# Graph layer with typed messages: the first two batches take turns by message type, and the split of the message planes is spread over more steps

### Which function is being tuned?

```
h = relu(layernorm(x))                      # x: 6250 x 128, float32
src_h = h[src]                              # 206250 edges, sorted by dst
for t in range(3):
    msg = relu(src_h @ W_e[t].T + b_e[t])
    msg = where(edge_type == t, msg, 0)
    parts.append(segment_sum(msg, dst, 6250))
agg = concat([relu(h)] + parts)             # 6250 x 512
for t in range(3):
    updated = where(node_type == t, agg @ W_n[t].T + b_n[t], updated)
out = x + updated + h
```

### What does the change do?

Products are numbered by `PART`, a list of (batch, type): type 0 of batch 0, type 0 of batch 1, type 1 of both, type 2 of both, and from batch 2 on type after type in each batch as before. The 6 builds of batch 1 stand between the first products of batch 0, those of batch 2 between the products of the sixth part, and later ones as before. The last chunk is split in step 11 (it was 8), with one or two chunks in a step. Each first product with a chunk of the planes (`FIRST_USE`) waits for its split; the products of batch 1 wait for no split of their own. What counts and adds by batch or type looks them up in `PART`.

```diff
@@ -113,14 +113,20 @@
 
     def group_at(s):
         return NS - 1 - s
+    PART = [(b, t) for t in range(T) for b in range(2)] + [(b, t) for b in range(2, BATCHES) for t in range(T)]
+    Q_OF = {part: q for q, part in enumerate(PART)}
     DENSE = [("build", k) for k in range(BG)]
-    for b in range(BATCHES):
-        for k in range(BP):
-            if b + 1 < BATCHES and k % 3 == 0 and k // 3 < BG:
+    for q, (b, t) in enumerate(PART):
+        for c in range(MC):
+            if q in (0, 5) and c < BG:
+                DENSE.append(("build", (1 + (q == 5)) * BG + c))
+            k = t * MC + c
+            if 2 <= b < BATCHES - 1 and k % 3 == 0 and k // 3 < BG:
                 DENSE.append(("build", (b + 1) * BG + k // 3))
-            DENSE.append(("prod", b * BP + k))
-
-    SPLIT = (-1, -1, -1, 0, 0, 1, 1, 2, 2, 3, 3, 4, 4, 5, 5, 6, 6, 7, 7, 8, 8)
+            DENSE.append(("prod", q * MC + c))
+
+    SPLIT = (-1, -1, -1, 0, 0, 1, 1, 2, 3, 3, 4, 5, 5, 6, 7, 7, 8, 9, 9, 10, 11)
+    FIRST_USE = {Q_OF[0, m // MC] * MC + m % MC: m for m in range(BP)}
 
     def splits_at(s):
         return [m for m in range(BP) if SPLIT[m] == s]
@@ -143,7 +149,7 @@
             room = left / (D1 + 1 - s) - done
             z = at
             while (z < len(DENSE) and (room >= size(DENSE[z]) / 2 or s == D1)
-                   and not (DENSE[z][0] == "prod" and DENSE[z][1] < BP and s < SPLIT[DENSE[z][1]] + 2)):
+                   and not (DENSE[z][0] == "prod" and DENSE[z][1] in FIRST_USE and s < SPLIT[FIRST_USE[DENSE[z][1]]] + 2)):
                 room -= size(DENSE[z])
                 z += 1
             hand[s], left, at = DENSE[at:z], left - done - sum(size(piece) for piece in DENSE[at:z]), z
@@ -166,7 +172,7 @@
     def plan(hand):
         at = {i: s for s in range(D0, D1 + 1) for kind, i in hand[s] if kind == "prod"}
         last = [at[q * MC + MC - 1] for q in range(NQ)]
-        wide_done = [last[w // BW * T + T - 1] + 2 for w in range(NW)]
+        wide_done = [last[Q_OF[w // BW, T - 1]] + 2 for w in range(NW)]
         ready = [max([s for s in range(NS) if touches(group_at(s), i)] + [wide_done[w] for w in range(NW) if wide_touches(w, i)])
                  for i in range(NB)]
         order = sorted(range(NB), key=lambda i: (ready[i], i))
@@ -218,7 +224,7 @@
     def wide_bases():
         base, at, moves, first, seen = int(reach_d(0)[0]), {}, {}, int(reach_d(0)[0]), 0
         for b in range(BATCHES):
-            s = LAST[b * T] + 2
+            s = LAST[Q_OF[b, 0]] + 2
             low, high = int(reach_d(b * BW)[0]), int(reach_d(b * BW + BW - 1)[1])
             while gone(first, s) and first < low:
                 first += 1
@@ -233,7 +239,8 @@
 
     BASE_S, MOVES_S = ring_bases()
     BASE_D, MOVES_D = wide_bases()
-    MOVED_AT = sorted([(s, "s", s) for s in MOVES_S] + [(LAST[b * T] + 2, "d", b) for b in MOVES_D])
+    assert not {0, 1} & set(MOVES_D)
+    MOVED_AT = sorted([(s, "s", s) for s in MOVES_S] + [(LAST[Q_OF[b, 0]] + 2, "d", b) for b in MOVES_D])
     ADD_S, ADD_D, THROUGH, MOVED = [], [], [], {}
     n = 0
     for s in range(STEPS):
@@ -242,9 +249,10 @@
             MOVED["s", s] = n
         for q in range(NQ):
             if LAST[q] + 2 == s:
-                if q % T == 0 and q // T in MOVES_D:
-                    n += len(MOVES_D[q // T][2]) + 1
-                    MOVED["d", q // T] = n
+                b, t = PART[q]
+                if t == 0 and b in MOVES_D:
+                    n += len(MOVES_D[b][2]) + 1
+                    MOVED["d", b] = n
                 n += BW
                 ADD_D.append(n)
         if s < NS:
@@ -258,7 +266,7 @@
         if any(touches(g, i) for g in range(NS)):
             out.append(("s", i - BASE_S[min(step, NS - 1)]))
         if any(wide_touches(w, i) for w in range(NW)):
-            out.append(("d", i - BASE_D[max(b for b in range(BATCHES) if b == 0 or LAST[b * T] + 2 <= step)]))
+            out.append(("d", i - BASE_D[max(b for b in range(BATCHES) if b == 0 or LAST[Q_OF[b, 0]] + 2 <= step)]))
         return out, max([wait] + [MOVED[m] for m in moved])
 
     def sums_of(s):
@@ -849,11 +857,11 @@
 
             def product(i):
                 q, c = divmod(i, MC)
-                t = q % T
+                t = PART[q][1]
                 if c == 0 and q >= 2:
                     pe.wait_ge(acc_add, ADD_D[q - 2])
-                if i < BP:
-                    pe.wait_ge(m_low, i + 1)
+                if i in FIRST_USE:
+                    pe.wait_ge(m_low, FIRST_USE[i] + 1)
                 pe.wait_ge(dig_ok, i + 1)
                 for e in range(MC):
                     m = pe.matmul(psQ[q % 2][0:BW * SL, 0:3 * D + 1], dig_f[:, slot_of(i), e, :],
@@ -1007,7 +1015,7 @@
             def counted(i):
                 q, k = divmod(i, BG)
                 if k == 0 and q >= 2:
-                    act.wait_ge(dig_ok, (q - 1) * BP)
+                    act.wait_ge(dig_ok, (Q_OF[q - 2, T - 1] + 1) * MC)
                 for p in UNITS[i % 3]:
                     m, n = bank_of(i, p), CUT[p + 1] - CUT[p]
                     a = k // 3 * SL + CUT[p]
@@ -1367,9 +1375,9 @@
                 add_to(ring_s[:, :, at_col(cols[g % 4], WG, LEFT + RING_S * P - WG)], psS[:, 0:T * WG].rearrange("p (t w) -> p t w", t=T), ADD_S[s])
 
             def dense_add(q):
-                b, t = divmod(q, T)
-                if t == 0:
-                    if b in MOVES_D:
+                b, t = PART[q]
+                if t == 0 or b < 2:
+                    if t == 0 and b in MOVES_D:
                         shift(ring["d"], MOVES_D[b], LAST[q] + 2, MOVED["d", b])
                     dve.load(dense_cols, col_d[0:1, b, :])
                 dve.wait_ge(d_turn, q + 1)
@@ -1379,8 +1387,8 @@
 
             def digits(p):
                 q, c = divmod(p, MC)
-                b, t = divmod(q, T)
-                if p % BP == 0:
+                b, t = PART[q]
+                if t == 0 and c == 0:
                     dve.wait_ge(d_count, BW * PIECES * (b + 1))
                 if SLOT_USER[p] is not None:
                     dve.wait_ge(d_prod, SLOT_USER[p] + 1)
@@ -1405,7 +1413,7 @@
                 dve.wait_ge(d_prod, (q + 1) * MC)
                 if q >= 2:
                     dve.wait_ge(d_turn, q - 1)
-                dve.tensor_scalar(seen[:, q:q + 1], psQ[q % 2][0:BW * SL, 3 * D:3 * D + 1], UNIT / LANE[q % T], None, ALU.mult)
+                dve.tensor_scalar(seen[:, q:q + 1], psQ[q % 2][0:BW * SL, 3 * D:3 * D + 1], UNIT / LANE[PART[q][1]], None, ALU.mult)
                 dve.tensor_reduce(slots[:, q % 2, :], psQ[q % 2][0:BW * SL, 0:3 * D].rearrange("p (v d) -> p d v", v=3),
                                   AX_X, ALU.add).then_inc(d_sum, 1)
```

### Where does the old version spend its time?

The page is one execution under the profiler, slowest core; times in us unless marked ns, Lnnn a source line. Parts: engine busy times, 40 slices in busy tenths (PEclk is TensorE's granted clock), DMA queues, the critical chain, the costliest instruction groups (busy, mean ns, idle before and its releaser), DMA issues.

```text
span 1396.9 us, 21276 instructions
## 1 busy us (share of the span) xinstructions
PE 1232.9 (88%) x7537; PEld 800.1 (57%) x7537; DVE 863.6 (62%) x2783; ACT 288.2 (21%) x565; POOL 846.6 (61%) x861
## 2 busy tenths in 40 slices
PE   6865788998898998989989889998999899988997
PEld 3543445655565565655656555666666565655665
DVE  6686965465665656575565755567557666666532
ACT  5863611111111111111111111111111111111100
POOL 3046866566666666666666566666566666666663
PEclk9986969999999999999999999999999999999998
DMA  9784321111211121212122112112121222221211
GB/s 240 247 235 123 98 57 48 48 46 51 54 50 50 50 57 50 56 46 56 43 56 56 48 50 54 49 50 51 50 52 48 55 52 53 53 53 50 52 50 40
DMA packets 91028, 95.22 MB, mean 68 GB/s; under 512 B 18054, under 2 KB 76093, under 8 KB 90922
## 3 DMA queue, kind: packets, MB, share of 16 engines
q0 software_dynamic: 26624, 54.58, 15.5%
q1 hardware_dynamic: 63820, 39.04, 9.9%
q10 hardware_dynamic: 478, 0.23, 0.1%
HBM read 77.74 MB, written 16.05 MB: 67 GB/s over the span
## 4 chain that ended last, share of the span: by engine, by line
PE 68%; DVE 14%; issue 8%; another core or an unknown queue 6%; SPq 2%; ACT 1%; DVEq 1%; DMA 1%; ACTq 0%
PE ps L859 39%; PE ps L824 11%; PE ps L845 7%; PE ps L882 5%; DVE arena L1257 4%; DVE lhot L1271 2%; DVE fields L1389 2%; PE ps L877 2%; PE ps L761 1%; DVE own L1432 1%; PE ps L866 1%; DVE fields L1417 1%; DVE jmid L1257 1%; DVE slots L1409 1%
## 5 line engine op out<-in xcount | busy, mean ns | idle before, releaser
L701 POOL DMA_INDIRECT rows<-message_table,idx x832 | 833.9, 1002 | 501.8 <-issue 218.1
L859 PE MATMUL ps<-mem,fields 128*128 128x385 bf16 x3822 | 726.0, 339 | 41.5 <-issue 35.3
L859 PEld LDWEIGHTS ps<-mem,fields 128*128 128x128 f16 x3822 | 381.1, 103 | 319.5 <-issue 101.4
L1015 ACT CAST arena<-ps 128x490 int16<-128x490 f32 (+2 forms) x364 | 195.8, 587 | 978.3 <-remote 486.8
L1389 DVE TENSOR_SCALAR fields<-arena 128x896 int16<-128x896 int16 x546 | 204.9, 404 | 201.4 <-PE ps L859 107.9
L824 PE MATMUL ps<-onehot,rows 128*128 128x27 f32 x1664 | 214.2, 268 | 48.2 <-DVE ring_s L1345 30.8
L824 PEld LDWEIGHTS ps<-onehot,rows 128*128 128x128 f32 x1664 | 215.9, 196 | 69.5 <-issue 60.5
L1257 DVE TENSOR_SCALAR arena<-iota_j,jkey,wkey 128x441 bf16<-128x441 f16 (+3 forms) x676 | 216.0, 384 | 5.7 <-PE ps L845 3.1
L845 PE MATMUL ps<-arena,lhot 128*128 128x294 bf16 (+8 forms) x1040 | 146.7, 278 | 12.6 <-issue 10.1
L1345 DVE TENSOR_TENSOR ring_s<-ps,ring_s 128x60 f32 x208 | 44.2, 213 | 143.1 <-remote 71.1
L845 PEld LDWEIGHTS ps<-arena,lhot 128*128 128x128 bf16 x1040 | 86.8, 103 | 48.0 <-issue 21.5
(11 more groups left out here) (146 smaller groups left out, 601.3 us busy)
## 6 DMA issues: line engine op xcount, KB each, us to landing
rows<-message_table,idx POOLq DMA_INDIRECT x832
mem<-message_table SPq DMA_DIRECT2D x21, 448.0 KB
message_table<-mem SPq DMA_DIRECT2D x25, 192.0 KB, 2.1
message_table<-rows SPq DMA_DIRECT2D x24, 192.0 KB, 2.0
own_hT<-mem SPq DMA_DIRECT2D x49, 64.0 KB, 1.8
own<-own_hT SPq DMA_DIRECT2D x49, 64.0 KB
own<-in_x_dram SPq DMA_DIRECT2D x48, 64.0 KB
out_dram<-own SPq DMA_DIRECT2D x48, 64.0 KB
```

The costliest lines, as they stand in the source:

```text
L701: pool.indirect_dma_start(out=rows[:, s % SLOTS, u, :], out_offset=None, in_=table_rows, in_offset=bass.IndirectOffsetOnAxis(ap=idx[:, gro ...
L859: m = pe.matmul(psQ[q % 2][0:BW * SL, 0:3 * D + 1], dig_f[:, slot_of(i), e, :], planes[:, t, c * MC + e, 0:3 * D + 1], start=(c + e == 0), ...
L1015: act.copy(counts[q % 2][:, :, a:a + n], psB[m % 3][:, 0:HB * n].rearrange("p (w h) -> p h w", w=n)).then_inc(d_count, 1)
```

### How fast was the old version?

| what | before |
|---|---|
| median of 3 runs | 1391.48 us (1387.32 to 1395.42) |
| the profiled execution's own time | 1398.69 us |
| its span | 1396.9 us |
| PE busy | 1232.9 us (88%) |
| DVE busy | 863.6 us (62%) |
| POOL busy | 846.6 us (61%) |
| ACT busy | 288.2 us (21%) |
| PE on the chain that ended last | 68% |

### What did the forecast say?

TensorE was taken to bound the long stage and VectorE the stage of the splits. The terms -5.3 - 3 + 2 summed to about -6 us, giving 1385.5 us, with a range from 1374 to 1397.

### Did it help?

Run time stayed within half a per cent, up by 0.31%.

The changed kernel takes 1392.42 us (median of 42 runs, 1382.72 to 1400.31), the kernel before 1389.43 us (median of 42 runs, 1376.65 to 1400.68). The ratio is 1.0031, with a 95% interval of 1.0017 to 1.0045: slower by about 4.3 us by the ratio (the two medians differ by 3.0), where some 6 us less had been forecast. The time lies inside the range, the sign is wrong.

What follows compares the result with a forecast made beforehand.

Steps and rivals of the forecast that it cites:

- the sign: Whole kernel: about 6 us less than before; chances faster by over 0.5% 0.42, within 0.5% 0.42, slower by over 0.5% 0.16.
- the term for the two buffers: Split stage until step 13: VectorE and TensorE wait for each other over the pair of digit buffers, costing 1 to 3 us.
- its way to the other side: Two buffers chain the engines: 1 us more in each of 12 steps, 1398 us; slower by over 0.5% given 0.16.
- The term for the work moved out of the long stage: Long stage: 12 units, four products at 1.32 us each, move out of it into the split stage, saving 5.3 us.
- The term for more even work on VectorE: Up to step 13: VectorE's work nearly the same but more even, saving 2 to 4 us of TensorE's waiting.
- holding products back: Steps 6, 7 and 10 to 12: later splits hold products back, some 33 units missing, leaving a gain of 12.

### Why was the prediction wrong?

**The main cause.** The changed kernel loses because it puts up to four products a step into the stage in which the digits of the counts have only two buffers. VectorE then waits for TensorE's products within the step (17.9 us in 16 waits between 127 and 212 us, where the kernel before has 6.7 us in 2), reaches its splits late, and TensorE waits for VectorE in turn. A third buffer, with nothing else changed, took the waits to 5.9 us and the kernel from 1.0031 to 0.9965 of the kernel before (interval 0.9936 to 0.9994), about 9 us. The same buffer in the kernel before changed nothing (0.9992, interval 0.9964 to 1.0020), and with the new order but the old split steps it gave 17 us (1.0136 to 1.0013).

**The step that failed: the term for the two buffers.** The prediction named this mechanism and put 1 to 3 us on it; only its way to the other side had more, 1 us for each of 12 steps. It measured 9 us in timed runs, give or take 4.5. The size could have been bounded beforehand from the rows of before and the lists: a wait lasts about as long as a product, 1.32 us at full clock, and in steps 2 to 10 of the changed order 11 digits need a buffer that a product of their own step must first give back (1 in the order before), so at most 11 x 1.32 = 14.5 us. I had taken only a small remainder after overlap, but there was little slack to overlap with: VectorE was busy 19.58 of 20 us in one window of the stage before, and 71.6 of 85 us over the whole of it.

**The part that came by TensorE's clock had been left out.** From step 1 to step 13 the changed kernel does the same dense work with two buffers and with three, but TensorE is busy 68.2 us for it at a mean granted clock of 0.84 with two, and 62.9 us at 0.90 with three: some 5 of the 11.6 us by which that stretch of the profile is shorter (6 matmul records fewer with three could stand for about 1 us of it). With the old split steps and the new order it is 84.9 us at 0.83 against 75.1 us at 0.91. Three profiles whose dense work in that stretch is that of the kernel before lie between 64.6 and 68.0 us, at 0.78 to 0.81, so both differences are larger than the spread, each from one profile a kernel. The means are a mix of the levels 1.2 and 2.4 GHz; two products in a row take 2.47 us at the upper one and 4.28 us in the changed kernel's row at 145.36 us. In both pairs the kernel with the higher clock is the one whose TensorE stood still less, 12.4 against 18.7 us and 15.0 against 26.7. The Trainium skill says in "TensorE: Matmul & The Clock Gate", Part 1, that the throttled state is the default and activity releases it; the two pairs agree. So what the third buffer gave is not waiting alone; how much of the timed 9 us is clock was not separated.

**The term for the work moved out of the long stage was a little too large, and its gain is not seen apart.** The forecast was 12 units of the lists (a product is 3, so four products), worth 5.3 us at TensorE's full price of 1.32 us a product. The lists give 13 units by step 13 (the prediction read 64 units for steps 2 to 10 before where they hold 71, but only the difference enters). What such a unit costs later is seen in the time from step 13 to step 207: on average 1177.8 us in two kernels with the work of the kernel before done by then, and 1165.6 us in two with 40 units more, 0.3 us a unit or 0.9 us a product. So the gain was about 4 us, an estimate from profiles that differ among themselves by 3 to 6 us. It may have been less: with the new split steps alone 34 units fewer are done by step 20, and the rest takes 1129.7 us against 1135.7 in the kernel before, so these units seem to cost nothing there. The net loss of 4.3 us plus this gain makes some 8 us, about what the third buffer gave back.

**The term for more even work on VectorE is not seen either.** The forecast put 3 us on it. After the gain of 4 us and the loss of 9 us hardly anything is left for it in the net loss of 4.3 us. VectorE's work from step 0 to step 13 did stay nearly the same (75.4 us, 77.1 before). I had also thought that holding products back must cost, and it did not: with the new split steps alone, in the old order, the kernel takes 0.9962 of the kernel before (0.9936 to 0.9987), about 5 us less, though it does 31 units fewer up to step 13.

**Two halves against each other.** New split steps alone 0.9962; new order alone 1.0136 (1.0095 to 1.0178); both 1.0031. On top of the new split steps the new order costs 0.7%, about 10 us, and with a third buffer nothing (0.9965 against 0.9962). The profiles say where: against the kernel with the new split steps alone the changed kernel takes 7.4 us more from step 0 to step 20, with the third buffer 2.2 us more, and behind step 20 the three agree within 3.3 us (1129.7, 1129.6 and 1126.4).

**What stays open.** With three buffers the new order still brings nothing over the new split steps alone; filling empty steps gained little, since steps with less work were also shorter (with the new split steps alone, steps 4, 6, 8 and 10, with 3 units and one chunk to split, take 3.9 to 4.8 us, and steps 5, 7 and 9, with 8 or 9 units and two chunks, 6.1 to 7.7). Why the kernel with the new split steps alone is faster was not taken apart. Its stage is 14 us shorter between step 1 and step 13, with three builds and eight products less, but a stall in which TensorE's matmuls come one at a time falls behind step 13 there (a step of 23.1 us) and inside the stage in the kernel before (a step of 13.3 us), so the 14 us, and the 9 us that it takes more behind step 13, can't be read as the price of its work.

### What carries over to other kernels?

Before moving work into a stage with room, count the buffers between the two engines there, per step and not on average: as soon as a step holds more pieces than buffers, each further piece makes the one engine wait about one piece of the other, here 1.3 to 1.5 us, and what it does behind that wait comes late too. What the kernel loses by it depends on the slack: 23 us for 42 such pieces (0.55 us each) where VectorE was busy 60% of the time, 9 us for the 8 that a third buffer took away where it also had the splits to do. Count the clock in as well: for the same matmuls TensorE was busy 5 to 10 us longer in the kernels in which it had to stand more. Price the same unit of work in both stages: filling light steps gains only if the unit is cheaper there than where it came from, and a step with less to do may simply have been shorter. When the length of a stage is read from single profiles, read it for kernels that do not differ there too: two that are alike up to step 10 differed by 10 us here. And when a change has two halves, time each: here one alone was faster by 0.4%, the other slower by 1.4%, and together they looked like a change that does little.

### What did the runs show that I had not expected?

In the stage in which the planes are loaded, VectorE stands still for up to 10.9 us at a time with no releaser that the profile can name. In the kernel before, the chain that ended last shows it as:

```profile
113.41 10.85 another core or an unknown queue
```

It lies between step 0 and step 1 there (the additions are 16.5 us apart), and in the same kernel with a third digit buffer these two are only 5.8 us apart, while another wait of the same kind, 5.0 us, lies later. In the kernel whose pair of buffers is kept to step 60, which is the same up to there, it is 8.1 us long and ends at 131.8 us, behind step 1. A second kind of stall, in which TensorE's matmuls come one at a time with 0.2 to 2.3 us between them, lies between 193.5 and 206.8 us in the kernel before, between 185.2 and 201.3 us in the same kernel with a third digit buffer, and between 192.8 and 215.9 us with the new split steps alone. Such stalls are larger than the effect that was looked for, which is why the readings above rest on the timed ratios and on VectorE's waits for products, not on one profile's span. What causes them was not tried.
